# The slots' token table by one-hot matmuls beside the shared stage, and rows of maxima issued ahead of the stacks in attention

## What was changed

In routing, the place is no longer made: lane and tile of each slot are kept apart as float32 (`lane_f`, `tile_f`). POOL makes float32 copies of the token numbers and of 0 to 143. The zero table and its store are gone.

In the shared stage, POOL's scatters are gone. Instead, in each batch, DVE compares lanes 0 to 127 with `lane_f` of the batch's 4 columns and both choices (`lanes`, 128 x 1024 elements), POOL multiplies this by the token number (`token_of_lane`), DVE compares tiles 0 to 143 with `tile_f` (`tiles`, 128 x 1152), and PE sums 8 float32 products of the two at the end of the batch (`rows_of_slots`) in bank 0 of the ring. DVE adds the [128, 144] result to the table on chip (`take_table`). The sum over all batches is the table, since each slot has at most one token. `add_bias` moves from DVE to POOL. `qk(b, 0)` now waits for the table's sum, the others for `take_v` and `take_out` as before. The experts read `keep["table"]` and load nothing.

In attention, SP's loop issues the rows of unit u + 1 first. Then comes the load of `part` at q = 0, and a stack is loaded in two halves at two units instead of at once. The waits of the loads are those of the unit at which the whole stack was loaded.

```diff
@@ route_pairs
-            do(v.scalar_tensor_tensor(out=keep["place"][:], in0=r["lane"][:], scalar=float(ST), in1=r["tile"][:],
-                                      op0=ALU.mult, op1=ALU.add))
+            order.done(v.tensor_copy(keep["lane_f"][:], r["lane"][:]))
+            do(v.tensor_copy(keep["tile_f"][:], r["tile"][:]))
@@ phase_route, POOL
-            nc.gpsimd.memset(table_zero[:], 0).then_inc(iota_made, 1)
+            nc.gpsimd.iota(iota_lane[:], pattern=[[1, ST]], base=0, channel_multiplier=0).then_inc(iota_made, 1)
...
+            nc.gpsimd.tensor_copy(keep["token_f"][:], keep["token"][:]).then_inc(const_made, 1)
+            nc.gpsimd.tensor_copy(keep["iota_f"][:], iota_lane[:]).then_inc(const_made, 1)
@@ phase_shared, POOL: the scatters' step() and its loop are removed
+            def add_bias(b):
+                i = b % XR
+                pool.wait_ge(x_here[i], 16 * (b // XR + 1))
+                nc.gpsimd.tensor_tensor(part[i][:], part[i][:], bias[:].unsqueeze(1).broadcast_to([P, TB, D]),
+                                        ALU.add).then_inc(xb_ready, 1)
+            def token_of_lane(b):
+                pool.wait_ge(lane_ready, b + 1)
+                if b >= 1:
+                    pool.wait_ge(table_in_psum, b)
+                token = keep["token_f"][:, TB * b:TB * b + TB].unsqueeze(1).unsqueeze(3).broadcast_to([P, 2, TB, P])
+                nc.gpsimd.tensor_tensor(lane_token[:], lane_hot[:], token, ALU.mult).then_inc(token_ready, 1)
+            pool.wait_ge(w_here, 64)
+            for b in range(B):
+                add_bias(b)
+                token_of_lane(b)
@@ phase_shared, DVE
-            def add_bias(b):
...
+            def lanes(b):
+                if b >= 1:
+                    dve.wait_ge(token_ready, b)
+                nc.vector.tensor_tensor(
+                    lane_hot[:], keep["iota_f"][:, 0:P].unsqueeze(1).unsqueeze(1).broadcast_to([P, 2, TB, P]),
+                    keep["lane_f"][:, :, TB * b:TB * b + TB].unsqueeze(3).broadcast_to([P, 2, TB, P]),
+                    ALU.is_equal).then_inc(lane_ready, 1)
+            def tiles(b):
+                if b >= 1:
+                    dve.wait_ge(table_in_psum, b)
+                nc.vector.tensor_tensor(
+                    tile_hot[:], keep["iota_f"][:].unsqueeze(1).unsqueeze(1).broadcast_to([P, 2, TB, ST]),
+                    keep["tile_f"][:, :, TB * b:TB * b + TB].unsqueeze(3).broadcast_to([P, 2, TB, ST]),
+                    ALU.is_equal).then_inc(tile_ready, 1)
+            def take_table(b):
+                dve.wait_ge(table_in_psum, b + 1)
+                if b == 0:
+                    nc.vector.tensor_copy(table[:], ps_ring[0][:, 0:ST]).then_inc(table_taken, 1)
+                else:
+                    dve.wait_ge(table_taken, b)
+                    nc.vector.tensor_tensor(table[:], ps_ring[0][:, 0:ST], table[:], ALU.add).then_inc(table_taken, 1)
...
                 gate(b, 0)
-                add_bias(b)
+                lanes(b)
                 low_h(b, 0)
...
                 sum_x(b)
+                tiles(b)
                 low_qk(b, 3)
                 for o in range(2):
                     take_out(b, o)
+                take_table(b)
+            dve.wait_ge(table_taken, B)
+            nc.vector.tensor_copy(keep["table"][:], table[:])
@@ phase_shared, PE
-                    pe.wait_ge(*((v_ready, 2 * (b - 1) + j + 1) if j < 2 else (part_ready, 2 * (b - 1) + j - 1)))
+                    pe.wait_ge(*((table_taken, b), (v_ready, 2 * b), (part_ready, 2 * b - 1), (part_ready, 2 * b))[j])
...
+            def rows_of_slots(b):
+                pe.wait_ge(token_ready, b + 1)
+                pe.wait_ge(tile_ready, b + 1)
+                pe.wait_ge(v_ready, 2 * b + 1)
+                for n in range(2 * TB):
+                    last = nc.tensor.matmul(ps_ring[0][:, 0:ST], lane_token[:, n // TB, n % TB, :],
+                                            tile_hot[:, n // TB, n % TB, :], start=(n == 0), stop=(n == 2 * TB - 1))
+                last.then_inc(table_in_psum, 1)
...
                 for o in range(2):
                     down(b, o)
+                rows_of_slots(b)
@@ phase_attention, SP: load_stack(b, g) is now load_half(b, g, 0) and load_half(b, g, 1)
             for u in range(U):
                 b, q = u // Q, u % Q
-                if q == 0:
-                    if 1 <= b and b + 1 < B:
-                        sp.wait_ge(st_in_psum, 8 * u)
-                        load_stack(b + 1, 1)
-                    load_part(b)
-                if q == 2 and b + 2 < B:
-                    sp.wait_ge(st_in_psum, 8 * u)
-                    load_stack(b + 2, 0)
-                    load_v(b + 2)
                 if u + 1 < U:
                     top_rows(u + 1)
+                if q == 0:
+                    load_part(b)
+                if q < 2 and 1 <= b < B - 1:
+                    sp.wait_ge(st_in_psum, 8 * Q * b)
+                    load_half(b + 1, 1, q)
+                if q >= 2 and b + 2 < B:
+                    sp.wait_ge(st_in_psum, 8 * (Q * b + 2))
+                    load_half(b + 2, 0, q - 2)
+                    if q == 2:
+                        load_v(b + 2)
                 if q == 3 and b >= 1:
                     store_out(b - 1)
```

More of the change, by code:

```diff
@@ L481, in phase_shared @@
     QK = 2 * KD
+    ST = sh.SLOT_TILES
     XR = 3
@@ L511, in phase_shared @@
         eye2 = sb("eye2", [P, 2, M])
+        lane_hot = sb("lane_hot", [P, 2, TB, P])
+        lane_token = sb("lane_token", [P, 2, TB, P])
+        tile_hot = sb("tile_hot", [P, 2, TB, ST])
+        table = sb("table", [P, ST])
         ps_gu = [[ps(f"ps_gu{f}{g}", [P, N]) for g in range(2)] for f in range(KF)]
@@ L527, in phase_shared @@
         out_in_psum, xb_ready, part_ready = sem("out_in_psum"), sem("xb_ready"), sem("part_ready")
-        staged = sem("staged")
-        in_table = [sem(f"in_table{i}") for i in range(2)]
+        lane_ready, token_ready, tile_ready = sem("lane_ready"), sem("token_ready"), sem("tile_ready")
+        table_in_psum, table_taken = sem("table_in_psum"), sem("table_taken")
         picked, own_made = sem("picked"), sem("own_made")
@@ L925, in phase_experts @@
         w_rows = [w[:].rearrange("p e k f -> p (e k) f") for w in w_part]
-        table = sb("table", [P, ST], I32)
+        table = keep["table"]
         stage = [sb(f"stage{i}", [P, 2], I32) for i in range(U)]
@@ L959, in _ @@
         def _(sp):
-            sp.dma_start(table[:], dram["table"].rearrange("(p j) o -> p (j o)", p=P)).then_inc(table_here, 16)
             for c in range(CHUNKS):
@@ L1640, in build @@
     scratch("part", [sh.T, sh.D])
-    scratch("table", [slots, 1], I32)
     scratch("y", [slots, sh.D])
@@ L1652, in build @@
             slot=sb("slot", [P, 2, sh.NT], I32),
-            place=sb("place", [P, 2, sh.NT], I32),
+            lane_f=sb("lane_f", [P, 2, sh.NT]),
+            tile_f=sb("tile_f", [P, 2, sh.NT]),
+            token_f=sb("token_f", [P, sh.NT]),
+            iota_f=sb("iota_f", [P, sh.SLOT_TILES]),
+            table=sb("table", [P, sh.SLOT_TILES], I32),
             token=sb("token", [P, sh.NT], I32),
```

34 lines of the change are left out of this document (13 added, 21 removed).

## The computation

```python
# attention: 16 heads of 16 features, blocks of 64 tokens (M = 8 per sequence)
q, k, v = qkv of xn
c = mean over blocks of q  @  (mean over blocks of k).T
block_mask = (c >= best c of the row) | eye          # one block and the own one
scores = where(block_mask repeated to tokens, q @ k.T * SCALE, -inf)
attention = softmax(scores) @ v @ proj_w.T + proj_b

# ffn: a shared expert and the 2 best of 16 experts per token
shared = silu(xn @ Sg) * (xn @ Su) @ Sd
probs = softmax(xn @ Wr);  topk_p, topk_i = top_k(probs, 2)
routed = sum over experts e of  (silu(xn @ Wg[e]) * (xn @ Wu[e]) @ Wd[e]) * weight of e for the token
```

## Where the time went without the edit

| | us |
|---|---|
| median of 3 runs | 1898.07 |
| lowest and highest | 1896.49, 1913.38 |
| the profiled execution's own time | 1898.76 |
| its span, first to last instruction | 1897.0 |
| busy PE, DVE, ACT, POOL | 1445.0, 1133.7, 855.2, 613.6 |
| mean granted TensorE clock | 0.87 of 2.4 GHz |

### One profiled run, no edit

How to read it: one execution, slowest core, us unless ns; L and a number is a source line. 1 busy time by engine, 2 the same in 40 slices (tenths; PEclk the granted TensorE clock), 3 DMA queues, 4 the chain that set the end, 5 groups by cost and what they waited for, 6 DMA issues and landing times.

```text
span 1897.0 us, 25880 instructions
## 1 busy us (share of the span) xinstructions
PE 1445.0 (76%) x8536; PEld 830.8 (44%) x8537; DVE 1133.7 (60%) x1621; ACT 855.2 (45%) x1199; POOL 613.6 (32%) x726
## 2 busy tenths in 40 slices
PE   5616623999974999865578888787878888878797
PEld 2205412888874888851123333333323333333233
DVE  6684210666654555535467777676767676857783
ACT  2202100443322555531355656555646555655565
POOL 2107776000024666630122223232323233222251
PEclk9967655999985999985789998888879888988999
DMA  5504210655665555567636464555555555646420
GB/s 179 177 0 142 78 56 12 221 208 213 224 218 183 167 162 163 156 134 110 116 66 118 96 105 93 96 102 98 96 93 107 93 97 101 111 80 106 91 60 23
DMA packets 141457, 225.36 MB, mean 119 GB/s; under 512 B 21624, under 2 KB 102904, under 8 KB 134712
## 3 DMA queue, kind: packets, MB, share of 16 engines
q1 hardware_dynamic: 124216, 188.43, 42.5%
q0 software_dynamic: 17152, 35.74, 7.1%
HBM read 132.08 MB, written 90.32 MB: 117 GB/s over the span
## 4 chain that ended last, share of the span: by engine, by line
PE 24%; DMA 17%; DVE 5%; SPq 4%; ACT 3%; issue 1%; another core or an unknown queue 0%; DVEq 0%; ACTq 0%
DMA at_stack<-at_top_part 17%; PE at_ps_pv L1542 9%; PE at_ring L1530 6%; PE at_ring L1517 5%; DVE at_top L1440 4%; SPq L1279 3%; ACT at_pt L1393 2%; PE at_ps_w L1570 1%; DMA at_stack<-at_o_unit 1%; PE at_ps_w L1560 1%; PE at_ps_w L472 1%; PE at_ps_w L1553 0%; DVE at_on_part L1464 0%; DVE at_top_part L1445 0%
## 5 line engine op out<-in xcount | busy, mean ns | idle before, releaser
L1440 DVE TENSOR_REDUCE at_top<-at_ring 128x2 f32<-128x1024 f32 x512 | 619.9, 1221 | 293.5 <-PE at_ring L1517 279.4
L1393 ACT ACTIVATE at_pt<-at_ring 128x1024 f32<-128x1024 f32 x512 | 510.6, 1025 | 383.4 <-PE at_ring L1530 358.5
L1530 PE MATMUL at_ring<-at_stack 58*128 58x512 f32 x1024 | 263.4, 527 | 147.1 <-DMA at_stack<-at_top_part 133.3
L1542 PE MATMUL at_ps_pv<-at_pt,at_vx 128*32 128x512 f32 x2048 | 303.8, 668 | 5.3 <-ACT at_pt L1393 2.0
L1517 PE MATMUL at_ring<-at_stack 56*128 56x512 f32 x1024 | 246.1, 478 | 56.1 <-DMA at_stack<-at_o_unit 26.3
L1530 PEld LDWEIGHTS at_ring<-at_stack 58*128 58x128 f32 x1024 | 100.6, 199 | 384.8 <-DMA at_stack<-at_top_part 143.0
L1351 POOL COPY at_vx<-at_v_raw 128x256 f32<-128x256 f32 x64 | 25.1, 395 | 677.0 <-PE at_ps_pv L1542 653.9
L1517 PEld LDWEIGHTS at_ring<-at_stack 56*128 56x128 f32 x1024 | 108.5, 208 | 173.2 <-ACT at_pt L1393 119.4
L1002 POOL DMA_INDIRECT ex_xg<-scratch_xn,ex_stage x144 | 139.4, 968 | 81.3 <-POOL ex_stage L996 45.4
L598 POOL DMA_INDIRECT scratch_table<-sh_stage_token,sh_stage_place x128 | 127.6, 997 | 48.8 <-issue 42.3
L1360 POOL DMA_INDIRECT at_yg<-scratch_y,at_stage x128 | 122.5, 957 | 39.8 <-issue 31.1
(11 more groups left out here) (179 smaller groups left out, 2243.8 us busy)
## 6 DMA issues: line engine op xcount, KB each, us to landing
scratch_qk<-sh_qk_part SPq DMA_DIRECT2D x128, 256.0 KB
at_stack<-scratch_qk SPq DMA_DIRECT2D x128, 256.0 KB
scratch_y<-ex_y SPq DMA_DIRECT2D x72, 256.0 KB
at_stack<-scratch_qk SPq DMA_DIRECT2D x128, 128.0 KB
x_in<-in_x SPq DMA_DIRECT2D x16, 512.0 KB, 4.7
scratch_xn<-xn SPq DMA_DIRECT2D x16, 512.0 KB, 3.2
sh_part<-in_x SPq DMA_DIRECT2D x16, 512.0 KB
scratch_v<-sh_v_out SPq DMA_DIRECT2D x16, 512.0 KB
```

The lines of the kernel that those rows point to most:

```text
L1393: nc.scalar.activation(pt[t][:, pi], ring[place["st", k] % RING][:], ACT.Exp, scale=float(HD) ** -0.5).then_inc(exp_ready, 1)
L1440: v.tensor_reduce(top[u % 2][:].rearrange("p (r c) -> p r c", r=2)[:, :, 4 * pi + t], ring[place["s", k] % RING][:], AX, ALU.max).then_inc ...
L1530: last = nc.tensor.matmul(ring[place["st", k] % RING][:, r, :], stack[1][b % 2][rows, 2 * q + pi, t * P:(t + 1) * P], stack[0][b % 2][rows ...
L1542: last = nc.tensor.matmul(ps_pv[32 * i:32 * i + 32, :], vx[:, t, 4 * (u % Q) + i, :], pt[t][:, i % 2, i // 2, :], start=(t == 0), stop=(t ...
```

## On the chip

The kernel now needs 12.0% less time.

The changed kernel takes 1674.37 us (median of 4 runs, 1673.53 to 1675.19), the kernel before 1901.82 in the runs beside it: a ratio of 0.880 (95% interval 0.875 to 0.884). The forecast was 1676. The profiled execution after has a span of 1671.8 us where the one before has 1897.0: 225.2 us less. The kernel before doesn't keep one time: in the runs beside the experiments its medians were 1911.59 to 1922.94 us, so a ratio there stands 0.5 to 1% lower than it would against 1901.82, and parts of the time are compared by the marks of the traces.

The account below looks back on a forecast made before the run. PE was taken as held up by POOL's scatters in the shared stage and by rows queued behind loads in attention. -64.5 + 0.5 + 0.2 - 157 - 1.5 = -222.3 from 1898.76 gave 1676 us, range 1640 to 1755.

Parts of the forecast that it names:

- Scatter out: Shared stage: removing POOL's 128 scatters frees PE, gaining 115 us; bounds 0 and 115.
- the four-byte writes: Shared stage: guess that something of the scatters' four-byte writes holds PE, since gathers of whole rows elsewhere do not.
- One-hot matmuls: Shared stage, PE: 16 instructions per batch at 0.122 us add 1.95 us per batch, all on the path.
- The upper end (3.5): Shared stage, PE: upper bound in us per batch for the added one-hot matmuls, from L846's 0.216 each.
- the slower rival at 1.22 each: Shared stage: 256 float32 matmuls at L411's longest time add 281 us, giving 1957 us; chance 0.02.
- DVE and POOL: Shared stage: DVE's added work is no bound; POOL's 4.3 us per batch stay hidden unless they hold up DVE.
- The lock: Shared stage: two-input DVE and POOL instructions wait for each other; 0 to 2.2 us per batch, taken as 1.2.
- The rival in which DVE is fully held up: Shared stage: POOL's sums cost the full 2.2 us per batch, giving 1692 us; chance 0.2.
- The batch: Shared stage: 16.83 + 1.95 + 1.2 = 19.98 us a batch, batch 15 ending at 484.0 instead of 548.54.
- Rows first: Attention, SP's queue: rows ahead of halved stack loads cut a batch from 62.21 to 51.0 us, gaining 157 us.
- the 1.6: Attention: us per batch allowed for late rows, 0.8 for each of the units with q = 2 and 3.
- The 49.43: Attention: us from 1794.81 to 1844.24 for the last four units without waits, taken as the batch's pace without waits.

Follow-up runs that it names:

- the best kernel with them: Kernel before with scatters in pairs over each batch, the change's attention, and batch 1's loads behind the rows: 1609.34 us, ratio 0.839.
- the best with the one-hot table: Changed kernel with POOL's bias sum late, one-hot operands as float32r, and batch 1's loads behind the rows of units 1 and 2: 1627.27 us, ratio 0.847.

## Review

### Why the prediction was right

*Scatter out: right in size, wrong in its guess of the kind.* 115 us were put on the scatters, and without them the stage is 116.4 us shorter. (The mean of the 128 issues is 127.6 / 128 = 1.00 us, not 0.97; nothing hangs on it.) That it would be the four-byte writes was wrong; what holds the engines up is a dense train of indirect DMAs. The argument that experts' and attention's gathers leave PE at its pace was true, but rows of 512 bytes don't make the difference. The gathers stand differently in time: in pairs in the experts (651.07, 652.35, then 654.28), in fours in attention. The experts' pairs are nearly as dense as the train, 0.62 issues per us against 0.79, and their code is a loop on PE and ACT, so whether the gaps or the loop spares them wasn't separated. How a train holds the others up is still open. The trace shows their instructions late without a releaser ("issue", "remote"), and not which resource they wait for.

*One-hot matmuls.* 0.122 forecast, 0.117 measured; 1.95 and 1.87 us a batch. The upper end (3.5) and the slower rival at 1.22 each weren't near.

*DVE and POOL.* The lock was taken at half its upper end, 1.2 us a batch; undoing it gave 1.48. Half way was a guess between 0 and 2.2, so that it came near is luck. The step was off in its course: of the two DVE instructions that were to wait, only `low_x` did, by 2.14 us, for the bias sum. POOL's product took 2.28 us, not 1.89, and hid beside DVE steps that read PSUM, which stayed at 0.68. Its extra 0.39 us fits a wait for the first `low_h`, which has both inputs in SBUF and starts 0.16 us ahead of it in this batch (431.70 and 431.86); no run takes the two apart. The Trainium skill's page SBUF — State Buffer (section SBUF: two separate sides) has the lock for a DVE instruction with two SBUF inputs against GpSimd. This trace agrees: 3.36 us beside a POOL sum, 0.68 beside a POOL product for a DVE step with one input in PSUM. The rival in which DVE is fully held up (2.2 us a batch) was nearer the mark than the half-way value in that one meeting, but only 1.48 of its 2.14 us reach PE.

*The batch.* 19.98 forecast, 20.27 measured; the last store at 484.0 and 483.94. That they agree to 0.1 us is luck, for three errors cancel. Batch 0 was to end 3.15 us later and ended 0.2 later: the kernel before had its own first scatters in it (181.17, against 179.72 without them), and a batch's one-hot matmuls stand behind the store of its `part`, so their 1.95 us don't belong to batch 0. The next 14 batches took 0.29 us more each than forecast, 4.1 in all, and the last one 1.2 less: it has no `low_x` of a next batch to be held up, and its 18.80 us are those of a batch with the bias sum late (18.79). From the last store to the maxima of unit 0 0.5 was forecast and 0.8 measured.

*Rows first.* The backlog ahead of the rows was the cause, as argued from the earlier trace rows, and attention's gain of 157 came out as 164.2. That a wait costs more than its length was right too: with the clock at 1.00 the same matmuls take 57.6 us less, beside the idle time that went. What was off is the size of a batch, 49.43 + 1.6 us. No wait for rows is left in the middle, so the 1.6 weren't there, and a batch without them is 50.5, not 49.43. The 49.43 were the last four intervals of before; its plain units are as fast as those in the middle (12.00 and 11.88, against 11.98 and 11.87), but the turn's and the final's had 12.09 and 13.46 where the middle has 12.9 and 13.8. What holds these two up the lists show only as short waits for DVE's maxima, DVE being 662.05 of 790 us busy. So the 1.6 for waits that never came covered most of the 1.1 by which the batch was too short: that is luck, and 0.5 us a batch, 7 in all, is what remains. The same four units at the end of the stage take 50.88 in the changed kernel instead of 49.43, which is part of the 4.7 us at the end that no step had. 7 us too little here and 4.7 too much there nearly cancel. It also wasn't seen that the edit holds two remedies, either of which is enough.

Sum: -64.6 + 0.8 - 1.8 - 164.2 + 4.7 = -225.1, or -225.2 before rounding, where -222.3 was forecast.

### What to carry to other kernels

A long train of indirect DMAs from POOL can slow every other engine though no row of the profile names it. Before replacing it with arithmetic, spread it: in pairs behind milestones of the batch the same 128 scatters cost nothing that the batches show, and the best kernel with them is 18 us faster than the best with the one-hot table. A small transfer that is due within a few us goes ahead of large loads in its queue or gets only a short load ahead of it; one of the two was enough here. And when an elementwise step moves to POOL, place it beside DVE steps that read PSUM.

### What the runs showed of the hardware

Beside a dense train of indirect DMAs (0.96 us each, 0.30 apart), PE issued 140 matmuls from 200 to 320 us with scatters of four bytes, 84 with rows of 512 bytes and 90 with gathers of four bytes, against 683 without any. With a pair and a train of four and two in each batch it issued all 683. A DVE subtraction of 1024 elements took 3.36 us beside a POOL sum and 1.22 where none ran beside it. A DVE step with one input in PSUM kept its 0.68 us beside a POOL product. A float32 product of 144 columns took two instructions of 0.117 us, a float32r one about 0.11 us in one.
